# Storing the output with 32 indirect scatters from POOL in place of eight direct stores from SP

## Chip, core and metric

The kernel runs on one core of a Trainium2 chip. The metric is device time in microseconds of that core. The kernel before was timed three times: 711.29, 712.69 and 715.35 us; the median is 712.69 us.

## What is computed

Two layers of gated cross-attention with a mixture-of-experts block behind each, over 32 sequences of 128 tokens of width 128. Cut to what matters:

```python
x = x + tanh(g_xattn[0]) * L0_xattn(layernorm(x), ctx)   # x is (32, 128, 128), float32
x = x + tanh(g_ffn[0])   * L0_ffn(layernorm(x))          # 8 experts, top 2
x = x + tanh(g_xattn[1]) * L1_xattn(layernorm(x), ctx)   # 16 heads, biases, masked keys
x = x + tanh(g_ffn[1])   * L1_ffn(layernorm(x))          # 8 routed experts and a shared one, hidden width 96
return x
```

The change touches only how the last x leaves the chip.

## The kernel before

The 4096 tokens are 32 tiles of 128 tokens (NB = 32), taken in eight groups of four tiles (TG = 4, NG = 8). All of x stays in SBUF in `x_all` (128 partitions, 32 tiles, 128 columns of float32), and every stage adds its result to it. Four stages follow one another, named a to d after their buffers: attention of layer 0, experts of layer 0, attention of layer 1, experts of layer 1. Each engine has a program of its own, written by hand; the parts of one engine are collected in a list (`sp_parts`, `pool_parts` and so on) and run one after the other. Order between engines is kept by semaphores alone.

Stage d, the last one, runs group by group. For each group PE makes seven chunks of hidden columns (`up`, L1636 for the router weights spread over the columns; every product is three matmuls, L414 to L416, of high and low parts), ACT takes the SiLU (L1693), DVE multiplies (L1741) and scales (L1748), ACT and DVE split the result into a high and a low part (`act_high` L901, `dve_low` L907), and PE multiplies back (`down`). PE stays three chunks ahead with `up` (LAG = 3). When a group's seven chunks are through, ACT copies the sum (`act_y`, L911), PE transposes it (`pe_y`, L916) and DVE adds it to `x_all` (`dve_residual`, L922), which raises the semaphore `xd.res` by one. `dve_place` (L884, L885) is a pair of small copies per group that prepare the router weights.

The output is stored by SP, in `sp_d`, the last of SP's parts: a loop over the eight groups that waits for `xd.res` to reach the group's number and then issues one direct store of the group's four tiles (L1811; 256 KB, 512 rows of 512 bytes in the output). Two semaphores, `s_out[0]` and `s_out[1]`, count the landed stores of even and odd groups; SP waits for both after the loop. POOL has no part in stage d: its last work is the layer norm of stage c (`pool_c`).

Of the kernel before, what the change touches and what calls it, by code (L numbers as in the profile page):

```python
# [25 lines left out]
BF16 = mybir.dt.bfloat16  # L26
F16 = mybir.dt.float16
U8 = mybir.dt.uint8
ALU = mybir.AluOpType
ACT = mybir.ActivationFunctionType  # L30
AX = mybir.AxisListType

P = 128
D = 128
NB = 32
TG = 4
NG = NB // TG
# [117 lines left out]
def flamingo_kernel(nc, x, ctxT, mask, gates, ident_in, rank_in, weights, wq0, wk0, wv0T,  # L155
# [5 lines left out]
    def sb(name, shape, dt=F32):  # L161
        return scope[0].enter_context(nc.sbuf_tensor(name, shape, dt))
# [7 lines left out]
    def sem(name):  # L170
        return ctx.enter_context(nc.semaphore(name))

    with ctx:
# [4 lines left out]
        x_all = sb("x_all", [P, NB, D])  # L178
# [39 lines left out]
        eb1 = sb("eb1", [P, E])  # L218
        mask_u8 = sb("mask_u8", [P, S2], U8)
        mask_f = sb("mask_f", [P, SK])  # L220
# [31 lines left out]
        s_m0e = sem("m0_copied")  # L252
        s_out = [sem("out_stored0"), sem("out_stored1")]
        s_route = sem("routing_done")
        s_rchain = sem("routing_chain")
        s_re = sem("routing_exp")
        s_ract = sem("routing_act")
# [13 lines left out]
        sp_parts, act_parts, dve_parts, pe_parts, pool_parts = [], [], [], [], []  # L271
# [3 lines left out]
        def wait_apart(eng, s, value):  # L275
# [7 lines left out]
            else:  # L283
                eng.tensor_tensor(spare_q[:], half_neg[0:1, 0:1], half_neg[0:1, 0:1], ALU.add)


        class LayerNorm:
# [39 lines left out]
            def pool_rstd(self, q, g):  # L327
# [3 lines left out]
                link = Link(q, self.pchain, g, 1)  # L331
                link(q.tensor_scalar(ve[:, p, :], m[:, p, :, 1], EPS, None, ALU.add))
                q.tensor_tensor(rs[:, p, :], ve[:, p, :], half_neg[:], ALU.pow).then_inc(self.rstd_ready, 1)

            def dve_norm(self, v, g):
# [3 lines left out]
                for t in range(TG):  # L339
                    ins = v.tensor_scalar(xo[:, p, t, :], x_all[:, g.tile(t), :], m[:, p, t, 0:1],  # L340
                                          rs[:, p, t:t + 1], ALU.subtract, ALU.mult)
                ins.then_inc(self.xn_ready, 1)

            def pool_norm(self, q, g):
# [3 lines left out]
                q.tensor_tensor(xo[:, p], x_all[:, g.tiles(), :],  # L348
                                m[:, p, :, 0:1].broadcast_to([P, TG, D]), ALU.subtract).then_inc(self.centred, 1)
                q.wait_ge(self.rstd_ready, g.at(1, 1))  # L350
                q.wait_ge(self.centred, g.at(1, 1))
                q.tensor_tensor(xo[:, p], xo[:, p], rs[:, p, :].unsqueeze(2).broadcast_to([P, TG, D]),
                                ALU.mult).then_inc(self.xn_ready, 1)

# [346 lines left out]
        class Route:  # L701
# [9 lines left out]
            def link(self, v, ins):  # L711
                Route.links += 1
                ins.then_inc(s_rchain, 1)
                v.wait_ge(s_rchain, Route.links)
# [877 lines left out]
        def pool_clear(q_):  # L1592
# [15 lines left out]
        B = dict(hr=sb("d_hr", [P, 2, HC, GT]), hs=sb("d_hs", [P, 2, 1, GT]),  # L1608
                 hh=sb("d_hh", [P, 2, 1, GT], F32R), hl=sb("d_hl", [P, 2, 1, GT], F32R),
                 y=sb("d_y", [P, 2, GT]))  # L1610
        xd = ExpertPass("d", FC, B["y"])
        sg = B["hr"]
        d_silu, d_mul = sem("d_silu_done"), sem("d_product_done")
# [188 lines left out]
            pipeline3(v, step)  # L1802
        dve_parts.append(dve_d)

        def sp_d(sp):
            ov = out.rearrange("b p d -> p b d")
            with sp.Fori(0, NG // 2) as i:
                for c in range(2):
                    g = Group(i, c)
                    sp.wait_ge(xd.res, g.at(1, 1))  # L1810
                    sp.dma_start(ov[:, g.tiles(), :], x_all[:, g.tiles(), :]).then_inc(s_out[c], 16)  # L1811
            for c in range(2):
                sp.wait_ge(s_out[c], 16 * (NG // 2))
        sp_parts.append(sp_d)

        d_first["dve"] = dve_gate

# [106 lines left out]
```

## Time and profile before

| | |
|---|---|
| median of three timed runs | 712.69 us (711.29 to 715.35) |
| profiled execution, first to last instruction (its span) | 713.0 us |
| profiled execution against the median | 0.3 us longer |
| PE busy | 636.3 us, 89% of the span |
| DVE busy | 541.7 us, 76% |
| ACT busy | 428.6 us, 60% |
| POOL busy | 119.0 us, 17% |
| DMA | 29.38 MB, mean 41 GB/s |

The profiled execution's own time is the span that the trace gives, 713.0 us. Busy time counts arithmetic, not waiting, and not the instructions that issue a DMA; those stand in the rows as SPq, the queue of SP. A matmul's end is modelled, so consecutive matmuls overlap in the rows. The releaser of a wait is inferred from the semaphores.

### The profile page before, as it was taken

What the parts mean: (1) busy time and instruction counts of PE and PEld (TensorE: products, weight loads), DVE (VectorE), ACT (ScalarE), POOL (GpSimd) and SP (SyncE); (2) the same over time, 40 slices, a digit from 0 to 9 for tenths busy, and PEclk for the clock granted to TensorE, in tenths of its full rate; (3) what the DMA queues carried; (4) which work ended last, traced back from release to release, by engine and by line L of the source; (5) the groups of instructions that cost most, each with busy time, mean ns of one, the idle gap of its engine ahead of it and who ended that gap; (6) DMA issues with size and microseconds to landing.
All of it is one profiled execution on the core that took longest, in us unless ns stands there. A gap on an engine that the chain in (4) does not pass through costs nothing.

```text
span 713.0 us, 12515 instructions
## 1 busy us (share of the span) xinstructions
PE 636.3 (89%) x4078; PEld 499.7 (70%) x4078; DVE 541.7 (76%) x1235; ACT 428.6 (60%) x667; POOL 119.0 (17%) x143
## 2 busy tenths in 40 slices
PE   4766876999999999998599999999997799999996
PEld 3655664778778778776477767777765667788884
DVE  1666566889889879877578787787787569988885
ACT  3353331877777777775277776776775265555553
POOL 4756440110000000000500222022022100000000
PEclk9697655999999999999699999999999699999999
DMA  4422000000000000010244223323400000000000
GB/s 157 122 90 83 32 11 0 1 0 1 2 0 0 0 0 0 0 53 29 70 106 129 81 73 106 101 69 87 118 2 1 0 1 8 24 16 15 15 16 29
DMA packets 23708, 29.38 MB, mean 41 GB/s; under 512 B 3313, under 2 KB 17522, under 8 KB 23666
## 3 DMA queue, kind: packets, MB, share of 16 engines
q1 hardware_dynamic: 23666, 28.84, 14.0%
q8 instruction: 23, 0.38, 0.2%
q14 instruction: 19, 0.16, 0.1%
HBM read 19.99 MB, written 8.85 MB: 40 GB/s over the span
## 4 chain that ended last, share of the span: by engine, by line
PE 72%; DVE 15%; ACT 4%; issue 4%; POOL 2%; DMA 1%; SPq 0%; DVEq 0%; POOLq 0%; ACTq 0%
PE psum L414 13%; PE psum L416 13%; PE psum L415 13%; PE psum L1290 5%; PE psum L1305 3%; DVE c_mx L1461 3%; PE psum L1280 2%; DVE c_sm L1467 2%; PE psum L362 2%; PE psum L557 2%; PE psum L1281 2%; PE psum L957 2%; PE psum L1636 2%; PE psum L576 1%; PE psum L1330 1%
## 5 line engine op out<-in xcount | busy, mean ns | idle before, releaser
L414 PE MATMUL psum<-xh,w_hi 128*128 (+1 forms) x248 | 102.6, 414 | 0.4 <-ACT b_hr L1023 0.4
L1402 ACT ACTIVATE c_pt<-psum 77x512 f32<-77x512 f32 x128 | 74.7, 586 | 46.9 <-PE psum L1290 46.9
L415 PE MATMUL psum<-xl,w_hi 128*128 (+1 forms) x248 | 99.1, 400 | 0.0
L416 PE MATMUL psum<-xh,w_lo 128*128 (+1 forms) x248 | 98.9, 399 | 0.0
L1023 ACT ACTIVATE b_hr<-psum,b1s 128x512 f32<-128x512 f32 x128 | 80.8, 685 | 15.6 <-PE psum L416 15.5
L907 DVE TENSOR_TENSOR b_hl<-b_hs,b_hh 128x1024 fp32r<-128x1024 f32 x64 | 78.2, 1221 | 15.5 <-ACT b_hh L901 15.5
L1083 DVE TENSOR_TENSOR b_hs<-b_hr,psum 128x1024 f32<-128x1024 f32 x64 | 77.8, 1215 | 14.6 <-ACT b_hr L1023 13.0
L901 ACT ACTIVATE b_hh<-b_hs 128x1024 fp32r<-128x1024 f32 x64 | 67.9, 1061 | 33.2 <-PE psum L416 33.1
L1290 PE MATMUL psum<-ident,c_pf 128*77 128x128 f32 x512 | 74.8, 283 | 0.3 <-ACT c_pt L1402 0.3
L1290 PEld LDWEIGHTS psum<-ident,c_pf 128*77 128x77 f32 x512 | 58.3, 150 | 14.7 <-issue 10.2
L1461 DVE TENSOR_REDUCE c_mx<-psum 128x8 f32<-128x616 f32 x64 | 50.9, 795 | 18.9 <-PE psum L1281 18.5
L1407 ACT ACTIVATE c_pf<-c_sm,zero_col,exp_scale 128x616 f32<-128x616 f32 x64 | 57.4, 896 | 11.9 <-DVE c_sm L1467 11.7
L1467 DVE TENSOR_TENSOR c_sm<-psum,c_mx 128x616 f32<-128x616 f32 x64 | 51.2, 800 | 6.5
L414 PEld LDWEIGHTS psum<-xh,w_hi 128*128 128x128 f32 x248 | 47.8, 193 | 11.0 <-ACT b_hr L1023 0.9
L416 PEld LDWEIGHTS psum<-xh,w_lo 128*128 128x128 f32 x248 | 47.2, 190 | 11.5
L415 PEld LDWEIGHTS psum<-xl,w_hi 128*128 128x128 f32 x248 | 47.6, 192 | 9.4
L1693 ACT ACTIVATE d_hr<-psum 128x512 f32<-128x512 f32 x56 | 33.5, 598 | 33.2 <-PE psum L416 33.0
L1280 PE MATMUL psum<-mask_bf,ident_bf 128*128 128x312 bf16 x128 | 39.4, 314 | 15.2 <-DVE c_sm L1467 12.8
L901 ACT ACTIVATE d_hh<-d_hs 128x512 fp32r<-128x512 f32 x56 | 35.4, 632 | 29.0 <-DVE d_hs L1748 17.5
L414 PE MATMUL psum<-b_hh,w_hi 128*128 128x512 f32 x128 | 51.1, 399 | 0.9 <-DVE b_hl L907 0.9
L416 PE MATMUL psum<-b_hh,w_lo 128*128 128x512 f32 x128 | 50.6, 396 | 0.0
L415 PE MATMUL psum<-b_hl,w_hi 128*128 128x512 f32 x128 | 50.4, 394 | 0.0
(208 smaller groups left out, 1251.2 us busy)
## 6 DMA issues: line engine op xcount, KB each, us to landing
w_hi<-c_q_spread SPq DMA_DIRECT2D x24, 256.0 KB
stage<-in_weights SPq DMA_DIRECT2D x8, 576.0 KB, 4.0
c_q_spread<-w_hi SPq DMA_DIRECT2D x7, 512.0 KB, 3.1
ctxg<-in_ctxT SPq DMA_DIRECT2D x16, 156.0 KB, 4.3
c_k_spread<-w_lo SPq DMA_DIRECT2D x8, 312.0 KB, 2.2
x_all<-in_x SPq DMA_DIRECT2D x8, 256.0 KB, 2.9
out_dram<-x_all SPq DMA_DIRECT2D x8, 256.0 KB, 2.3
c_kb<-c_k_spread SPq DMA_DIRECT2D x48, 39.0 KB
```

The costliest lines, as they stand in the source:

```text
L414: pe.matmul(o, wh, h, start=start, stop=False)
L415: pe.matmul(o, wh, l, start=False, stop=False)
L416: return pe.matmul(o, wl, h, start=False, stop=stop)
L901: a_.activation(*self.high(q), ACT.Copy).then_inc(self.hi_done, 1)
L907: v.tensor_tensor(o, i0, i1, ALU.subtract).then_inc(self.lo_done, 1)
L1023: ins = a_.activation(Bb["hr"][:, q, c, :], Z[q][c], ACT.Relu, bias=b1s[:, e, c:c + 1])
L1083: v.tensor_tensor(Bb["hs"][:, q, :, :], Bb["hr"][:, q, :, :], SBC[q].unsqueeze(1).broadcast_to([P, HC, GT]), ALU.mult).then_inc(xb.scaled, 1)
L1290: ins = pe.transpose(bank[2 + q % 2][0:S2, j * P:(j + 1) * P], pf1[:, h % 2, (q % 2) * HQ + j, :], ident[:])
L1402: a_.activation(pt[:, q % NC4, :], bank[2 + q % 2][0:S2, :], ACT.Copy).then_inc(pt_done, 1)
L1407: a_.activation(pf1[:, h % 2, :, :], sm1[:, h % 2, :, :], ACT.Exp, bias=zero_col[:, 0:1], scale=exp_scale[:, 0:1]).then_inc(s1_exp, 1)
L1461: v.tensor_reduce(mm, s, AX.X, ALU.max).then_inc(s1_max, 1)
L1467: v.tensor_tensor(sm1[:, h % 2, :, :].rearrange("p (k j) s -> p k j s", k=2), s, mm.unsqueeze(3).broadcast_to([P, 2, HQ, S2]), ALU.subtrac ...
```

## The change

SP's part `sp_d` is gone, and POOL gets a part `pool_d` as the last of its own. It waits for the first residual, writes a table of row numbers with one IOTA (`row_of`, 128 partitions by 32 columns of int32; entry (p, t) is 128 t + p), waits for that, and then goes through the 32 tiles: ahead of every fourth one it waits for the group's residual, and for each tile it issues one indirect DMA that scatters the tile's 128 rows of 512 bytes (64 KB in all) to the rows of the output whose numbers stand in column t of the table. `s_out` is now counted by even and odd tiles, and POOL waits for both at the end. Bytes, rows and their places in the output are the same.

```diff
+        s_rows = sem("rows_numbered")
...
+        row_of = sb("d_row_of", [P, NB], I32)
...
-        def sp_d(sp):
-            ov = out.rearrange("b p d -> p b d")
-            with sp.Fori(0, NG // 2) as i:
-                for c in range(2):
-                    g = Group(i, c)
-                    sp.wait_ge(xd.res, g.at(1, 1))
-                    sp.dma_start(ov[:, g.tiles(), :], x_all[:, g.tiles(), :]).then_inc(s_out[c], 16)
+        def pool_d(q):
+            rows = out.rearrange("b p d -> (b p) d")
+            q.wait_ge(xd.res, 1)
+            q.iota(row_of[:], [[P, NB]], base=0, channel_multiplier=1).then_inc(s_rows, 1)
+            q.wait_ge(s_rows, 1)
+            for t in range(NB):
+                if t % TG == 0:
+                    q.wait_ge(xd.res, t // TG + 1)
+                q.indirect_dma_start(out=rows, out_offset=bass.IndirectOffsetOnAxis(ap=row_of[:, t:t + 1], axis=0),
+                                     in_=x_all[:, t, :], in_offset=None).then_inc(s_out[t % 2], 16)
             for c in range(2):
-                sp.wait_ge(s_out[c], 16 * (NG // 2))
-        sp_parts.append(sp_d)
+                q.wait_ge(s_out[c], 16 * (NB // 2))
+        pool_parts.append(pool_d)
```

On SP, at the end of the program before the change, the loop over the groups of stage d stands behind the loop of stage c (d_residual_done is the semaphore `xd.res`):

```order
L1237 DMA w_hi<-c_q_spread 32x4x512 x2
L117 REGISTER_ALU
L117 COMPARE_AND_BRANCH
L1807 UNCONDITIONAL_BRANCH
L1807 ISA
L1811 ISA [waits d_residual_done]
L1811 DMA out_dram<-x_all 128x4x128
L1810 REGISTER_ALU
```

After the change SP's program ends with the loop of stage c. On POOL, at the end of the changed program (its line numbers), the scatters stand behind the last layer norm of stage c:

```order
L334 TENSOR_SCALAR vpe<-mv 128x4 [waits c_ln_stats_ready]
L335 TENSOR_TENSOR rstd<-vpe,half_neg 128x4 [waits c_ln_pool_chain]
L350 TENSOR_TENSOR xn<-x_all,mv 128x512
L354 TENSOR_TENSOR xn<-xn,rstd 128x512 [waits c_ln_centred,c_ln_rstd_ready]
L1811 IOTA d_row_of 128x32 [waits d_residual_done]
L1816 DMA out_dram<-x_all,d_row_of 4096x128 [waits d_residual_done,rows_numbered]
L1816 DMA out_dram<-x_all,d_row_of 4096x128 x3
L1816 DMA out_dram<-x_all,d_row_of 4096x128 [waits d_residual_done]
```

The last two of these rows repeat, one wait and four scatters for each group, until 32 scatters are issued. The instructions of PE, DVE and ACT stand in the same order as before.

## Rows read from the trace of the kernel before

**Rows 1.** The page, part 1: busy time, share of the span, instructions.
```profile
PE 636.3 (89%) x4078; PEld 499.7 (70%) x4078; DVE 541.7 (76%) x1235; ACT 428.6 (60%) x667; POOL 119.0 (17%) x143
```
**Rows 2.** Windows from one store of stage d to the next; first row names the columns.
```profile
core 0: us, PE busy (x) PEld busy (x) DVE busy (x) ACT busy (x) POOL busy (x), PEclk, DMA share, GB/s
604.70:621.50 16.80, 16.80 (x77) 13.26 (x76) 15.89 (x35) 9.11 (x16) 0.00 (x0) 1.00 0.06 16
...
655.40:672.50 17.10, 17.10 (x80) 13.91 (x79) 14.38 (x26) 9.52 (x17) 0.00 (x0) 1.00 0.05 15
...
710.27:713.00 2.73, 0.00 (x0) 0.00 (x0) 0.00 (x0) 0.00 (x0) 0.00 (x0) 0.50 0.32 96
```
**Rows 3.** Chain of waits, its end: start us, us, what.
```profile
707.97 0.61 ACT d_y L911
...
708.71 0.64 PE psum L916 x4
...
709.38 0.69 DVE x_all L922
```
**Rows 4.** Line L1811, SP's stores: duration ns min/median/max, first and last start.
```profile
L1811 SPq DMA_DIRECT2D out_dram<-x_all x8: 378/379/425, 604.7 to 710.3; - x8
...
DMA to landing us min/median/max: 2.3/2.3/3.3
```
**Rows 5.** Timeline of SP, the last two stores: start us, us, what.
```profile
706.24 0.38 SPq L1811 DMA_DIRECT2D out_dram<-x_all  x1
...
710.27 0.38 SPq L1811 DMA_DIRECT2D out_dram<-x_all  x1
```
**Rows 6.** Fine windows over the last store, columns as in Rows 2.
```profile
710.50:711.00 0.50, 0.00 (x0) 0.00 (x0) 0.00 (x0) 0.00 (x0) 0.00 (x0) 0.50 0.00 0
711.00:711.50 0.50, 0.00 (x0) 0.00 (x0) 0.00 (x0) 0.00 (x0) 0.00 (x0) 0.50 0.56 170
711.50:712.00 0.50, 0.00 (x0) 0.00 (x0) 0.00 (x0) 0.00 (x0) 0.00 (x0) 0.50 0.95 289
712.00:712.20 0.20, 0.00 (x0) 0.00 (x0) 0.00 (x0) 0.00 (x0) 0.00 (x0) 0.50 0.58 164
```
**Rows 7.** DMA issues: queue, count, KB each, median us from issue to landing.
```profile
w_wq<-in_wq SPq DMA_DIRECT2D x1, 64.0 KB, 1.8
...
ident<-in_ident_in SPq DMA_DIRECT2D x1, 64.0 KB, 2.1
```
**Rows 8.** POOL's groups: operands, count, busy us, mean ns, idle before.
```profile
L333 POOL TENSOR_TENSOR rstd<-vpe,half_neg 128x4 f32<-128x4 f32 x32 | 33.2, 1037 | 2.7
...
L490 POOL TENSOR_TENSOR w_lo<-stage,w_hi 128x1152 fp32r<-128x1152 f32 x4 | 10.5, 2620 | 2.1 <-ACT w_hi L485 2.1
...
L332 POOL TENSOR_SCALAR vpe<-mv 128x4 f32<-128x4 f32 x32 | 7.5, 234 | 163.8 <-DVE mv L324 98.0 <-DVE mv L311 65.8
...
L1914 POOL MEMSET const-float32-0.0<- 128x1 f32 x1 | 0.1, 98 | 0.2 <-issue 0.2
```
**Rows 9.** Line L686, a small DVE operation of stage a: ns min/median/max.
```profile
L686 DVE TENSOR_SCALAR a_rg<-a_ri,tg x8: 229/972/1101, 18.7 to 103.7; 128x4 f32<-128x4 f32 x8
```
**Rows 10.** Timeline of POOL in stage a, 41 to 43 us.
```profile
41.22 1.04 POOL L348 TENSOR_TENSOR xn<-x_all,mv 128x512 f32<-128x512 f32 x1
```
**Rows 11.** Timeline of DVE in the same stretch.
```profile
41.44 0.85 DVE L686 TENSOR_SCALAR a_rg<-a_ri,tg 128x4 f32<-128x4 f32 x1
```
**Rows 12.** Timeline of DVE in stage d, behind the residual of 671.58.
```profile
671.58 0.68 DVE L922 TENSOR_TENSOR x_all<-psum,x_all 128x512 f32 x1
...
673.00 0.69 DVE L907 TENSOR_TENSOR d_hl<-d_hs,d_hh 128x512 fp32r<-128x512 f32 x1
...
674.20 0.17 DVE L884 COPY ss<-sc_h 128x32 f32 x1
...
675.05 0.69 DVE L907 TENSOR_TENSOR d_hl<-d_hs,d_hh 128x512 fp32r<-128x512 f32 x1
```

More of the change, by code:

```diff
@@ L28 @@
 U8 = mybir.dt.uint8
+I32 = mybir.dt.int32
 ALU = mybir.AluOpType
```

## Prediction

> **What bounds the kernel now.** I read the page first. PE is busy for 89% of the span and POOL for 17% [rows 1], so the question is not how much work POOL gets but whether it gets it where something waits. Next come the windows of stage d, cut at the moments at which SP stores a group [rows 2]. The reader is to see three things there. PE is busy in the whole of each 17 us window, so PE sets the pace. DVE is busy for 14.4 us of 17.1, which leaves it 2.7 us per group, but for 15.9 of 16.8 in the first window, where routing runs beside it. And POOL is idle in every one. So six of the eight stores lie under 17 us of PE work that doesn't depend on them. Only the end is bare: in the last 2.7 us no engine works, and what runs is the last store.
>
> The chain of waits ends with ACT's copy, PE's transposes and the last residual on DVE, from 709.38 for 0.69 us, to 710.07 [rows 3]. SP's rows give the rest [rows 4, 5]: the last store is issued at 710.27 and lands 2.3 us later, at 712.57; the span ends at 713.0, so 0.4 us lie behind the landing. One more thing in the timeline of SP matters: the store of the group before starts at 706.24, only 4.03 us ahead of the last one, where other groups are some 17 us apart.
>
> **The change part by part.** *Removed from SP:* eight stores with their waits and loop. Seven of them hide; with the last one goes its issue and landing, which the scatters have to replace. SP has nothing behind them, so nothing comes earlier there.
>
> *IOTA and first scatters on POOL.* Nothing is queued behind POOL's wait: stage d has no other POOL work, and no engine waits for POOL there. IOTA and any first-time cost lie between 604.7 and the second group's store at 621.5, a cover of 16.8 us [rows 2]. I cost them at nothing. Without that cover they would be worth what IOTA takes, by POOL's rows between 0.1 and 2.6 us [rows 8].
>
> *Scatters of groups 0 to 5.* Four per group, each a POOL instruction that has to make the addresses of 128 rows; call its time D. Four fit into 17 us as long as D is below 4.2 us, so they hide under PE, provided they don't slow DVE (a rival below). Their 64 KB transfers replace the 256 KB one at an equal sum; DMA is at 5 or 6% in these windows.
>
> *Scatters of groups 6 and 7.* Here they are exposed. Group 6's residual lets POOL start at about 706.24, where SP starts now; group 7's at 710.27. Four scatters take 4 D. If 4 D is above 4.03 us, that is D above 1.01, group 7 queues behind group 6, and the last scatter leaves POOL at 706.24 + 8 D. If D is smaller it leaves at 710.27 + 4 D.
>
> *The size of D.* No indirect DMA stands in the trace, so I bound it with POOL's own rows [rows 8]. From below: 0.10 us, a fill of one column on 128 partitions, an instruction that does next to nothing. From above: 2.62 us, a subtraction of 1152 columns. SP's issue of 512 rows takes 0.38 us [rows 4], but on another engine. The nearest rows are the two that handle a few values on each of 128 partitions: 0.23 us for one cheap operation on 128x4, and 1.04 us for the power on the same 128x4, the costliest work per value that POOL does here. A scatter fetches one number per partition and does per row work that no wide operation can share. I take the sum of the two, D = 1.27 us: a fetch like the cheap one and row work like the costly one. This is an estimate.
>
> *Landing.* From the end of SP's issue to the landing it is 2.3 - 0.38 = 1.9 us now. The bytes move from about 711.0 to 712.15 [rows 6], 1.15 us for 256 KB; the last scatter has a quarter, so it can save 0.86 us and land in 1.05. Loads of 64 KB land 1.8 and 2.1 us after their issue began [rows 7], some 1.4 to 1.7 after it ended if it takes SP the same 0.38 us. Bounds 1.05 and 1.9; I take 1.4, the near end of the 64 KB rows. Behind it stays 0.4 us.
>
> *Sum.* 706.24 + 8 x 1.27 = 716.40; + 1.4 + 0.4 = 718.2, against a span of 713.0: 5.2 us more. The span is 0.3 us above the median of the runs shown, 712.69, so the forecast for the median is **717.9 us**, 0.7% slower. With D at its ends: 0.10 us gives 710.27 + 0.4 + 1.05 + 0.4 = 712.1, that is 711.8 on the median, a gain of 0.9, because the smaller last transfer lands earlier; 2.62 us gives 706.24 + 20.96 + 1.8 = 729.0, or 728.7. About 0.5%, 3.6 us, is what a measurement of this kernel can tell from no change; on the median this line is at 716.25, which takes D = 1.06.
>
> A rule weighs against this. The rows show that a 256 KB store's transfer takes 1.15 us of the 2.3 us to its landing, so the larger half is not bytes [rows 4, 6]. The Trainium skill, DMA: Bandwidth & Descriptors, section Anatomy of one DMA, says that a DMA issued from POOL has a fixed cost of about 2.0 us, most of it the receipt of the last write, and that descriptor generation is small until many descriptors have been issued. By that page four short scatters would overlap and only one fixed cost would show: 710.27 + 2.15 + 0.4 = 712.8, no change. The trace can't decide it, since POOL issues no DMA before; its mechanism is the first rival.
>
> **The rivals.**
>
> 1. *Not slower: POOL makes the rows of a scatter fast.* Place: the last four scatters. It decides at D = 1.06, below which the sum stays under the 0.5% line; below 1.01 group 6 has also cleared POOL when group 7 comes. For it: SP issues 512 rows in 0.38 us, and POOL's plain operations on 128x4 take 0.23 us. Against it: POOL's work per value is slow in the power's row. With D = 0.5 the last scatter leaves at 710.27 + 2.0, and the end is 712.27 + 1.4 + 0.4 = 714.1, or 713.8 on the median, 0.15% more. The Trainium skill's page named above speaks for this case.
>
> 2. *The scatters hold up DVE.* In stage a there is a small DVE operation on 128x4 that takes 229 ns at best and 972 in the median [rows 9]. At 41.44 it takes 0.85 us and ends at 42.29, just when POOL's two-input operation, from 41.22 for 1.04 us, ends at 42.26 [rows 10, 11]. So POOL can hold a DVE operation until it is done. In the 5.1 us after a residual, in which a group's four scatters would run, DVE has two or three low parts (two inputs from SBUF) and two small copies [rows 12]. If three of these wait for a scatter's end, for the mean half of 1.27 us up to the whole, DVE loses 1.9 to 3.8 us per group and has 2.7 to spare, or 0.9 in the first window. That gives between 0 and 1.1 us per group on PE, up to 2.9 in the first: with 1.1 in five groups and 2.9 in one, 8.4 us, at most; 717.9 + 8.4 = 726.3, and half of that as the middle, 722.1. Against it: the scatter's own input on POOL's side is one number per partition, while the operations that hold DVE up read 512 columns twice, and most of DVE's work in stage d takes one input from PSUM. The Trainium skill, SBUF — State Buffer, section Who interferes with whom, says that DVE with two SBUF inputs contends with a POOL instruction that reads SBUF, and DVE's two-port copies with any POOL instruction. The trace agrees for the small operation, 972 ns in place of 229; for a scatter no run shows it yet.
>
> 3. *A scatter is long,* D above 2.2 us, as when each row number is fetched on its own: 706.24 + 8 x 2.62 + 1.8 = 729.0, or 728.7. Above 4.2 us the queue would grow from the second group on. For it: POOL takes 2.62 us where it works through 1152 columns; against it: 128 rows are far fewer values.
>
> **How the numbers follow.** Forecast, D from 1.06 to 2.2: 0.55. Rival 1: 0.25. Rival 2: 0.12. Rival 3: 0.08. The forecast's own range goes from 716.3 to 706.24 + 17.6 + 1.8 - 0.3 = 725.3. The range for 8 in 10 reaches below to D = 0.6 with a landing of 1.05 us, 710.27 + 2.4 + 1.05 + 0.4 - 0.3 = 713.8, and above to 726.5, which takes in rival 2 at its price; left out are rival 3, the lower part of rival 1 and what of rival 2 goes on top of a long D. Slower by over 0.5%: 0.55 + 0.12 + 0.08 = 0.75, less 0.01 for the spread of the runs. Within 0.5%: rival 1, 0.25. Faster by over 0.5% would need 709.1 us, before the last residual is even done: 0.01.
>
> **What would show it.** Right: POOL's rows show eight scatters back to back from about 706.2 to 716.4, each near 1.3 us, the last residual still ends near 710.1, and all of the lost time lies behind it. The scatters of groups 0 to 5 fill about 5 us of each 17 us window, and PE stays at 17 of 17. Rival 1 shows in scatters below 1.06 us and a POOL that waits for group 7. Rival 2 shows in low parts and copies longer than 0.69 and 0.17 us, and a last residual later than 710.1. Rival 3 shows in the scatter's duration itself. What would prove the sum wrong while the sign holds: a landing outside 1.05 to 1.9 us, or more than 0.4 us behind it.

## Result: slower by about 1.1 to 1.4%

The changed kernel takes 724.16 us in the median of four runs (722.61 to 725.17), the kernel before 713.15 us (711.29 to 715.35); the record's ratio of these runs is 1.0136, with a 95% interval of 1.0102 to 1.0171 (the two medians alone give 1.0154). A second, longer comparison, with 7 runs of the change and 22 of the kernel before, gives 1.0117 (1.0082 to 1.0152). The forecast was 717.9 us in a range of 713.8 to 726.5, and slower. The direction and the place were right; the loss behind the last residual is 8.0 us and not 5.2, and nearly all of the difference is one term that the sum put at 0.4 us: what passes behind the last landing.

Two things of measure first. In every run that lists both, the timed time is 1.8 us longer than the span (725.17 against 723.4 here), so the 713.0 us span of the kernel before stands for a run of about 714.8, which is 2.1 us above the median of its runs, and not 0.3. And the moment of the last residual wanders from run to run. Both drop out if a run is read from the end of its last residual to the end of its span; I call that the tail. Before, it is 713.0 - 710.07 = 2.9 us [rows 3]. After, it is 10.95 us, and the difference is the 8.0.

The page of the changed kernel, part 1 and, of the DMA queues, the row of POOL's (packets, MB, share of the 16 DMA engines' time); it now carries the whole output:

```profile
span 723.4 us, 12506 instructions
...
PE 641.5 (89%) x4078; PEld 504.3 (70%) x4078; DVE 542.1 (75%) x1235; ACT 428.7 (59%) x667; POOL 151.2 (21%) x176
...
q0 software_dynamic: 1024, 2.10, 0.8%
```

POOL has 32.2 us more to do than before [rows 1], but its share of the span doesn't say what they cost: what counts is where they lie. The scatter's line, with ns min/median/max and first and last start, and the time to its landing:

```profile
L1816 POOL DMA_INDIRECT out_dram<-x_all,d_row_of x32: 952/958/1477, 607.7 to 718.0; - x32
...
DMA to landing us min/median/max: 2.2/2.2/2.8
```

Windows of stage d, cut at the same moments as in [rows 2] (us, busy time and count of PE, PEld, DVE, ACT, POOL, then PE's clock, DMA share, GB/s):

```profile
604.70:621.50 16.80, 16.80 (x77) 13.25 (x76) 16.18 (x36) 9.02 (x16) 4.51 (x5) 1.00 0.05 16
...
655.40:672.50 17.10, 17.10 (x80) 13.91 (x79) 14.28 (x25) 9.57 (x17) 3.97 (x4) 1.00 0.04 15
```

PE is still busy in the whole of each window, with about 4 us of scatters beside it. Now the end. DVE's and POOL's timelines (start us, us, what, idle before and its releaser):

```profile
707.71 0.68 DVE L924 TENSOR_TENSOR x_all<-psum,x_all 128x512 f32<-128x512 f32 x1
708.59 0.69 DVE L909 TENSOR_TENSOR d_hl<-d_hs,d_hh 128x512 fp32r<-128x512 f32 x1 [0.19 <-ACT d_hh L903]
711.73 0.69 DVE L924 TENSOR_TENSOR x_all<-psum,x_all 128x512 f32<-128x512 f32 x1 [2.46 <-PE psum L918]
```

```profile
708.67 1.44 POOL L1816 DMA_INDIRECT out_dram<-x_all,d_row_of  x1 [11.93 <-DVE x_all L924]
710.41 0.96 POOL L1816 DMA_INDIRECT out_dram<-x_all,d_row_of  x1 [0.30 <-issue]
...
716.72 0.96 POOL L1816 DMA_INDIRECT out_dram<-x_all,d_row_of  x1 [0.30 <-issue]
717.99 0.96 POOL L1816 DMA_INDIRECT out_dram<-x_all,d_row_of  x1 [0.30 <-issue]
```

Eight scatters back to back, 1.26 us from start to start, the first 1.44 us long. When group 7's residual is done at 712.42, POOL is in its third scatter of group 6. The last scatter leaves POOL at 718.95 and lands at 717.99 + 2.2 = 720.2. Then 3.2 us more pass before the span ends at 723.4. The rows of the line that leaves the block (L174) say what they are:

```profile
L174 POOLq COMPARE_BRANCH  x1: 41/41/41, 720.3 to 720.3; - x1
L174 POOLq DRAIN  x1: 2686/2686/2686, 720.5 to 720.5; - x1
L174 SPq EVENT_SEMAPHORE  x1: 17/17/17, 723.3 to 723.3; - x1
```

COMPARE_BRANCH stands where POOL is past its last wait, the one for the landing. Each engine has one DRAIN row on this line, when its program is over, and then they meet: their EVENT_SEMAPHORE rows stand together at 723.2 to 723.3. The other engines' drains are done by 712.8; POOL's takes 2.686 us and all others wait for it. The same place in the kernel before:

```profile
L173 POOLq DRAIN  x1: 1137/1137/1137, 567.0 to 567.0; - x1
...
L173 SPq DRAIN  x1: 7/7/7, 712.8 to 712.8; - x1
```

There the last drain is SP's, 7 ns. POOL's, long before, waits for POOL's last operation (567.02 for 1.04 us) and ends 0.08 us behind it.

### The profile page after: what moved, and what is told of

Same layout as the page of the kernel before. It is cut to its first block, busy times and chain, and to the rows that moved or that the text cites. A ratio compares the mean times of both kernels' runs of the same rounds, so it can differ in the third digit from the quotient of the medians.

```text
span 723.4 us, 12506 instructions
## 1 busy us (share of the span) xinstructions
PE 641.5 (89%) x4078; PEld 504.3 (70%) x4078; DVE 542.1 (75%) x1235; ACT 428.7 (59%) x667; POOL 151.2 (21%) x176
## 3 DMA queue, kind: packets, MB, share of 16 engines
q0 software_dynamic: 1024, 2.10, 0.8%
## 4 chain that ended last, share of the span: by engine, by line
PE 72%; DVE 15%; issue 4%; ACT 4%; POOL 3%; DMA 0%; DVEq 0%; SPq 0%; ACTq 0%; POOLq 0%
PE psum L416 13%; PE psum L418 13%; PE psum L417 13%; PE psum L1292 5%; PE psum L1307 3%; DVE c_mx L1463 3%; PE psum L364 3%; PE psum L1282 2%; DVE c_sm L1469 2%; PE psum L559 2%; PE psum L1283 2%; PE psum L959 2%; PE psum L1639 2%; PE psum L602 2%; PE psum L578 1%
## 5 line engine op out<-in xcount | busy, mean ns | idle before, releaser
L416 PEld LDWEIGHTS psum<-xh,w_hi 128*128 128x128 f32 x248 | 47.8, 193 | 10.9 <-ACT b_hr L1025 0.9
L286 POOL TENSOR_TENSOR spare_q<-half_neg 1x1 f32<-1x1 f32 x18 | 3.4, 186 | 249.1 <-DVE mv L313 167.6
L418 PEld LDWEIGHTS psum<-xh,w_lo 128*128 128x128 f32 x248 | 47.2, 190 | 11.4
```

The source lines that it names most:

```text
L416: pe.matmul(o, wh, h, start=start, stop=False)
L418: return pe.matmul(o, wl, h, start=False, stop=stop)
```

## The experiments

What was to be told apart: whether the whole loss stands behind the last residual; what makes the drain long; what a scatter's price goes by; whether the queue of group 6 counts; and why one scatter took 1.44 us. The theory from these rows: eight scatters at 1.26 us from group 6's residual on, a landing of 1.25 us, and POOL's drain.

**sp_last_two.** SP stores groups 6 and 7, POOL scatters the rest.

```diff
+ for g in range(6, NG): sp.wait_ge(xd.res, g + 1); sp.dma_start(...)      # SP
- for t in range(NB):
+ for t in range(24):                                                     # POOL
```

> Groups 0 to 5 are scattered by POOL as in the change, groups 6 and 7 stored by SP as before; POOL waits for its own 24 scatters. Theory (the loss is only what stands behind group 6's residual: eight scatters at 1.26 us each, the landing, and POOL's drain of 2.69 us): the drain now lies at about 700 us beside PE, the end from the last residual to the end of the span is 2.9 us as before, time within 0.3% of the kernel before. Rival 1 (scatters beside DVE cost PE time): the last residual comes later by 2 us or more and the time is 0.3% or more above. Rival 2 (any program with scatters from POOL pays an exit at its very end): the tail is 5.6 us and the time 2.7 us above before.

Measured: 0.9999 of the kernel before (0.9975 to 1.0023). Its last residual and POOL's drain:

```profile
710.31 0.69 DVE L925 TENSOR_TENSOR x_all<-psum,x_all 128x512 f32<-128x512 f32 x1 [2.46 <-PE psum L919]
```

```profile
L174 POOLq DRAIN  x1: 2032/2032/2032, 696.8 to 696.8; - x1
```

The span is 713.8 us, so the tail is 2.8 us. 24 scatters beside PE cost nothing, and a drain at 697 costs nothing either. Both rivals fall. A number here wasn't expected: the drain takes 2.03 us and not 2.69.

**sp_waits.** The scatters as in the change, but SP waits for their landing.

```diff
- for c in range(2): q.wait_ge(s_out[c], 16 * (NB // 2))     # POOL
+ for c in range(2): sp.wait_ge(s_out[c], 16 * (NB // 2))    # SP
```

> All 32 scatters as in the change, but SP, not POOL, waits for their landing at the end, so that POOL's drain may start when the last scatter leaves POOL. Theory A (the drain is a fixed 2.7 us of POOL's own): it runs beside the landing, ends 2.7 us behind the last scatter's end, and the tail from the last residual's end falls from 10.95 to about 9.6 us, the time from 724.2 to about 722.8. Theory B (the drain waits until POOL's transfers are done and then takes its 2.7 us): the drain is longer, 3.9 us, tail about 10.8 us, time as with the change. Theory C (the drain itself costs nothing and POOL's wait was the cost): tail 8.2 us.

Measured: 1.0079 (1.0048 to 1.0110).

```profile
718.40 0.95 POOL L1816 DMA_INDIRECT out_dram<-x_all,d_row_of  x1 [0.30 <-issue]
```

```profile
L174 SPq COMPARE_BRANCH  x1: 38/38/38, 720.7 to 720.7; - x1
...
L174 POOLq DRAIN  x1: 9149/9149/9149, 712.9 to 712.9; - x1
```

The drain is now given out at 712.9 and waits in POOL's queue behind the scatters; it ends at 722.1, 2.7 us behind the last scatter's end at 719.35. The span is 722.3, the last residual ended at 712.85: tail 9.45 us, as theory A has it (9.6). The drain starts when POOL is free and doesn't wait for the transfers; beside them it is 1.5 us cheaper than behind them.

**iota_last.** SP stores all groups; POOL waits for them and then makes the table of row numbers, which nothing uses.

> All eight stores by SP as before; POOL then waits for their landing and makes the table of row numbers as the last work of the program, with no DMA from POOL. Theory (the 2.69 us drain comes with POOL's DMAs): the drain behind IOTA takes below 0.5 us, tail from the last residual's end about 3.7 us in place of 2.94. Rival (POOL's drain costs 2.7 us whenever POOL is the last engine): tail about 6.3 us.

```profile
L174 POOLq DRAIN  x1: 53/53/53, 710.0 to 710.0; - x1
```

The last residual ends at 707.23 and the span is 710.3: tail 3.1 us. POOL as the last engine costs next to nothing; its DMAs make the drain long.

**half_rows.** Two scatters of 64 rows for each tile, 64 in all.

```diff
+ for h in range(2):
+     s = slice(h * 64, (h + 1) * 64)
-     ... ap=row_of[:, t:t + 1] ... in_=x_all[:, t, :]
+     ... ap=row_of[0:64, h, t:t + 1] ... in_=x_all[s, t, :]
```

> Each scatter is cut in two of 64 rows, 64 scatters in all (two tables of row numbers). Theory (a scatter's 1.26 us is a fixed price of an instruction): pitch 1.26 us again, sixteen scatters at the end take 20.2 us, tail from the last residual's end about 21 us, time about 734. Rival (the price goes by rows): 0.48 us and the 0.30 between, pitch 0.78, sixteen take 12.5 us, tail about 13.3 us, time about 726.5.

```profile
L1819 POOL DMA_INDIRECT out_dram<-x_all,d_row_of x64: 887/892/1396, 607.7 to 727.1; - x64
```

```profile
L174 POOLq DRAIN  x1: 5299/5299/5299, 729.5 to 729.5; - x1
```

Half the rows take 0.892 in place of 0.958 us. So 64 rows are worth 0.066 us, about 1 ns each, and if the price is a straight line in the rows, some 0.83 us of a scatter are fixed, with 0.30 us to the next on top. The rival with a price by rows falls. The last residual ended at 712.47, the span is 735.0: tail 22.5 us, where the theory said 21, because the drain grew too, to 5.3 us. Three drains now lie on a line: (2.686 - 2.032) / 8 = 0.082 us per scatter from 24 to 32, (5.299 - 2.686) / 32 = 0.082 from 32 to 64. The next expectations were made with that.

**change_again.** The change once more, unedited, for the ratio against many runs of the kernel before.

> The change once more, as it stands. Theory (what it costs stands wholly behind the last residual): tail from the last residual's end to the end of the span 10.9 us against 2.9 before, so 8.0 us or 1.1% more, wherever the last residual falls; the moment of the last residual differs from run to run by some 2 us as it does in the kernel before. Rival (the scatters also delay the stages before the end): the ratio is 1.0136 or more with the tail unchanged.

Measured: 1.0117 (1.0082 to 1.0152). The last residual ends at 715.49, 3 us later than in the profile above, and the span is 726.4: tail 10.9 us. What moves is the part ahead of the end, and it does so before any store. The first low part of stage b (start us) in the kernel before, in the change, in its repeat, and in iota_last:

```profile
129.20 1.22 DVE L907 TENSOR_TENSOR b_hl<-b_hs,b_hh 128x1024 fp32r<-128x1024 f32 x1
```

```profile
131.50 1.22 DVE L909 TENSOR_TENSOR b_hl<-b_hs,b_hh 128x1024 fp32r<-128x1024 f32 x1
```

```profile
134.53 1.22 DVE L909 TENSOR_TENSOR b_hl<-b_hs,b_hh 128x1024 fp32r<-128x1024 f32 x1
```

```profile
126.25 1.22 DVE L909 TENSOR_TENSOR b_hl<-b_hs,b_hh 128x1024 fp32r<-128x1024 f32 x1
```

From there to the end of the last residual it is 580.87, 580.92, 580.96 and 580.98 us. Everything from stage b to the last residual takes the same time to 0.1 us with and without scatters in these four; over all twelve traces of this case it is 580.84 to 581.08. The wandering sits in the first 130 us, where the programs are the same; what causes it there no run here asks.

**scatter_last_two.** SP stores groups 0 to 5, POOL scatters groups 6 and 7 only.

```diff
+ for g in range(NG - 2): sp.wait_ge(xd.res, g + 1); sp.dma_start(...)     # SP
- for t in range(NB):
+ for t in range(NB - 2 * TG, NB):                                        # POOL
```

> The mirror of the run with SP at the end: SP stores groups 0 to 5 directly, POOL scatters only groups 6 and 7, eight scatters. Theory (POOL's drain grows by 0.082 us with each scatter of the whole program: 2.03 us after 24, 2.69 after 32, 5.30 after 64): drain 0.72 us, tail from the last residual's end about 9.0 us, up to 9.6 if the first scatter of the program is slower, time 0.9% above before. Rival 1 (the drain is a fixed price near 2.7 us, and the other two numbers have another reason): drain 2.7, tail 11 us. Rival 2 (the first 24 scatters cost time too): the ratio falls well below 1.008.

Measured: 1.0089 (1.0054 to 1.0125).

```profile
L174 POOLq DRAIN  x1: 726/726/726, 721.0 to 721.0; - x1
```

The drain was expected at 0.72 us. Tail 721.9 - 712.54 = 9.4 us. A fixed drain falls. The drain is 1.96 us shorter than the change's and the tail only 1.6 us. The first scatter, now POOL's first DMA, comes late:

```profile
709.41 1.21 POOL L1826 DMA_INDIRECT out_dram<-x_all,d_row_of  x1 [102.28 <-DVE x_all L925]
```

It starts 0.93 us behind the residual of 708.48, where the change's starts 0.28 us behind, and takes 1.21 us in place of 1.44, so some 0.4 us of the saving go there. In the changed kernel POOL's first scatter (607.74, 1.48 us) lies in group 0, under PE.

**sp_last_one.** Groups 0 to 6 by POOL, group 7 by SP (24 becomes 28 in the first edit).

> Groups 0 to 6 scattered by POOL (28 scatters), group 7 stored by SP. Theory: group 6's four scatters leave POOL 1.5 us behind the last residual's end, land 1.25 us later, then POOL's drain takes 0.07 + 28 x 0.082 = 2.36 us; tail about 5.5 us in place of 2.9, time 0.35% above before; SP's own store has landed at 2.5 us and decides nothing. Rival (the scatters' queue alone decides, the drain not): tail about 3.2 us.

Measured: 1.0049 (1.0019 to 1.0079). SP has its landing, and POOL drains:

```profile
L174 SPq COMPARE_BRANCH  x1: 38/38/38, 712.0 to 712.0; - x1
...
L174 POOLq DRAIN  x1: 2359/2359/2359, 712.6 to 712.6; - x1
```

2.36 us, as expected; the last residual ended at 709.59, the span is 715.2: tail 5.6 us. Even with SP storing the last group the tail is 2.7 us longer than before: POOL is past its own last landing 0.5 us later than SP, and then drains for 2.36 us.

**pool_direct.** Eight direct stores of 256 KB from POOL, no table.

```diff
+ q.dma_start(ov[:, g * TG:(g + 1) * TG, :], x_all[:, g * TG:(g + 1) * TG, :]).then_inc(s_out[g % 2], 16)
```

> Eight direct stores of 256 KB as before, but issued by POOL, no indirect DMA and no IOTA. Theory (a DMA from POOL has a fixed price near 0.8 us, about 0.001 us for each row, 0.3 us to the next, and 0.082 us in the drain): a store takes about 1.4 us on POOL, group 7 finds POOL free, drain 0.7 us, tail about 5 us, time 0.3% above before. Rival (POOL's price goes by rows, four times a scatter's): a store takes about 3.8 us, group 7 follows group 6, tail about 9 us, 0.85% above.

Measured: 1.0003 (0.9974 to 1.0031).

```profile
L1812 POOL DMA_DIRECT2D out_dram<-x_all x8: 750/752/1000, 607.0 to 712.6; - x8
...
DMA to landing us min/median/max: 2.7/2.7/3.0
```

```profile
L174 POOLq DRAIN  x1: 726/726/726, 715.5 to 715.5; - x1
```

The price was a miss: 512 rows in 0.75 us, not 1.4, so a direct store costs POOL less than a scatter of 128 rows and the 1 ns per row doesn't carry over. The first store takes 1.00 us; POOL's first DMA is longer here too, by 0.25 us. The drain is that of eight scatters to the nanosecond: it goes by DMAs, not by rows or bytes. Tail 716.5 - 712.29 = 4.2 us, 1.3 us more than before, which the timing can't tell from nothing.

**sp_six.** SP stores group 6 alone, so that POOL is free when group 7 comes.

```diff
+ if t // TG == NG - 2: continue                                          # POOL
+ sp.wait_ge(xd.res, NG - 1); sp.dma_start(...)                           # SP, group 6
```

> Group 6 alone is stored by SP; POOL scatters the seven others, 28 scatters. Theory (group 7's scatters queue behind group 6's): POOL is free at the last residual, its first scatter starts 0.27 us behind it, four take 4 x 1.26 us, landing 1.25, drain 2.36 us: tail 9.1 us in place of 10.9, time 0.85% above before. Rival (the queue doesn't matter, the last four scatters set the end in either case): tail 10.6 us, only the drain's 0.33 us less.

Measured: 1.0080 (1.0050 to 1.0110).

```profile
712.21 0.96 POOL L1819 DMA_INDIRECT out_dram<-x_all,d_row_of  x1 [15.96 <-DVE x_all L925]
...
715.99 0.96 POOL L1819 DMA_INDIRECT out_dram<-x_all,d_row_of  x1 [0.30 <-issue]
```

```profile
L174 POOLq DRAIN  x1: 2359/2359/2359, 718.5 to 718.5; - x1
```

The last residual ended at 711.93; the first scatter starts 0.28 us later; the tail is 721.1 - 711.93 = 9.2 us (9.1 expected). 1.75 us less than with the change, of which 0.33 is the shorter drain: group 6's queue is worth 1.4 us. In this are the 0.48 us by which its first scatter was long (1.44 for 0.96 us), the subject of the next run.

**pool_pause.** A fill of 1024 columns on POOL ahead of group 6's first scatter.

```diff
+ if t == NB - 2 * TG: q.memset(pause[:], 0.0)
```

> The change with one fill of 1024 columns on POOL (some 0.95 us) ahead of group 6's first scatter, so that this scatter starts behind DVE's low part and not during it. Theory (a scatter that starts while DVE runs an operation with two inputs from SBUF is held until that ends: 1.44 us in place of 0.96): the first scatter takes 0.96 us and the tail grows by 0.5 us to 11.4 us, not by 0.95. Rival (the first scatter of group 6 is slow for another reason): 1.44 us again, tail 11.9 us.

```profile
711.14 0.69 DVE L909 TENSOR_TENSOR d_hl<-d_hs,d_hh 128x512 fp32r<-128x512 f32 x1 [0.20 <-ACT d_hh L903]
```

```profile
711.01 0.95 POOL L1818 MEMSET d_pause<- 128x1024 f32 x1 [11.72 <-DVE x_all L924]
712.12 0.96 POOL L1819 DMA_INDIRECT out_dram<-x_all,d_row_of  x1 [0.16 <-issue]
```

Behind DVE's low part the first scatter takes 0.96 us. Tail 726.4 - 715.00 = 11.4 us, as expected: 0.95 us of new work cost 0.45, since 0.48 of waiting went. So a scatter that starts while this operation runs is held by it; in the changed kernel it started 0.08 us behind the operation's start. How long it is held goes by what is left of the operation. In the changed kernel 0.61 us were left, and the scatter took 0.48 us longer; at 659.02, 0.27 us were left, and it took 1.10 us, 0.14 longer. In half_rows 0.42, 0.56 and 0.62 us left gave 0.30, 0.44 and 0.50 us more (615.38, 628.82, 699.22). Each time it is 0.12 or 0.13 us less than was left. Two scatters of the changed kernel, at 643.18 and 677.41, start 0.02 us behind a low part's start and aren't held; there the low part takes 0.74 us. A direct store isn't either: in pool_direct group 6's starts 0.10 us into the same operation and takes 0.75 us like the others:

```profile
708.44 0.69 DVE L909 TENSOR_TENSOR d_hl<-d_hs,d_hh 128x512 fp32r<-128x512 f32 x1 [0.20 <-ACT d_hh L903]
```

```profile
708.54 0.75 POOL L1812 DMA_DIRECT2D out_dram<-x_all  x1 [15.91 <-DVE x_all L924]
```

| kernel | DMAs from POOL | tail, us | POOL's drain, us | ratio |
|---|---|---|---|---|
| before | 0 | 2.9 | 1.137, at 567, beside POOL's last operation | 1 |
| iota_last | 0 | 3.1 | 0.053 | one run |
| pool_direct | 8 direct | 4.2 | 0.726 | 1.0003 |
| scatter_last_two | 8 | 9.4 | 0.726 | 1.0089 |
| sp_last_two | 24 | 2.8 | 2.032, at 697 | 0.9999 |
| sp_last_one | 28 | 5.6 | 2.359 | 1.0049 |
| sp_six | 28 | 9.2 | 2.359 | 1.0080 |
| sp_waits | 32 | 9.45 | 2.7, beside the landing | 1.0079 |
| change, twice | 32 | 10.95 and 10.9 | 2.686 | 1.0136, 1.0117 |
| pool_pause | 32 | 11.4 | 2.686 | one run |
| half_rows | 64 | 22.5 | 5.299 | one run |

No version beats the kernel before. Two match it within their interval: sp_last_two, which leaves groups 6 and 7 to SP and drains POOL early, and pool_direct, which has one store of 0.75 us and a short drain behind the last residual. Eight DMAs from POOL aren't enough by themselves: scatter_last_two has eight as well and is 0.9% slower.

## Why the prediction was right, and where it missed

The sign, the place of the loss and the queue were right for the reasons given. That the median of 724.16 us lies within the stated range is in part luck: the upper end was set by rival 2 and by a long D, and neither came, while the term that did add to the loss isn't among them.

*What is removed, and groups 0 to 5.* Right: the first low part of stage b and the last residual are 580.9 us apart in either kernel, and sp_last_two is at 0.9999. What hides them is 17 us of PE per group against 5 us of scatters.

*D.* I took 1.27 us for a scatter as POOL is blocked by it. It is 0.958 us and 0.30 us to the next, 1.26. That is luck: the sum took two rows of plain operations, and half_rows shows that most of the price is fixed and only about 0.13 us goes by rows. The sum's two parts are not what a scatter consists of, and the sign "each near 1.3 us" isn't in the scatters' rows, only in the time from start to start.

*Queue of groups 6 and 7.* Right: group 7 finds POOL in group 6's third scatter, and sp_six takes the 1.4 us back. From the start of the eight to the last one's end it is 10.28 us, against 10.16 in the sum; the last 0.30 us drops out and the held first scatter adds 0.48.

*Landing.* 1.25 us behind the scatter's end, 1.4 in the sum, inside its bounds.

*Behind the landing.* This is the step that failed: "Behind it stays 0.4 us". It was carried over from a program whose last engine is SP. With POOL as the last one it is 3.2 us, 2.69 of them the drain. The prediction had named this as a sign that its sum is wrong, more than 0.4 us behind the landing; it had no term for an engine's drain, which the trace of before held only as a row that ends at 568 and said nothing about DMAs. With the terms as measured, start 0.08 us later, eight scatters 0.12, landing -0.15, behind it 2.77: 2.8 us more than 5.2, the 8.0 of the tails. The median moved by 11.0 us; the rest of that fits the wandering start, as the first comparison has only four runs of each kernel and the one with 22 runs of the kernel before gives 0.0117 x 716.4 = 8.4.

*Rival 1* fell by 0.2 us: it needed D below 1.06, and the scatter alone is 0.96. Half of its sign did appear, scatters below 1.06 us; the other half, a POOL that waits for group 7, didn't, because of the 0.30 us between two scatters. The Trainium skill, DMA: Bandwidth & Descriptors, section Anatomy of one DMA, has the fixed part at about 2.0 us; the trace agrees with that for one scatter, 2.2 us from its start to its landing. That descriptor generation is small can be set beside the price of a row here, about 1 ns. But what the prediction worked out from that page, four scatters that overlap so that one fixed cost shows, doesn't hold: four cost 4 x 1.26 us on POOL, one after the other, and the measurement decides.

*Rival 2* is there, but without a price. Some small copies are held until the scatter beside them ends. One starts at 625.68 and takes 0.37 in place of 0.17 us, to 626.05, while the scatter ran from 625.11 to 626.07:

```profile
625.68 0.37 DVE L887 COPY ss<-sc_l 128x32 f32 x1
```

Others aren't: the copy at 642.40 takes 0.17 us in a scatter from 641.91 to 642.87. In the changed kernel ten copies start inside a scatter, and three of them are held (625.68, 659.81, 659.90). The low parts aren't held when they start inside a scatter (692.54 for 0.68 us, the scatter from 691.99 to 692.95; all eleven such low parts take 0.68 or 0.69 us); where the scatter starts inside a low part, the scatter waits, as pool_pause shows. Here the Trainium skill, SBUF — State Buffer, section Who interferes with whom, agrees for some of the copies, and for the low part in one of two orders. DVE had the 0.2 us to spare, so PE never saw it; I had given this rival up to 8.4 us.

*Rival 3* fell with the scatter's 0.96 us.

## What to carry to other kernels

Price a DMA from POOL three times: what POOL spends on it, what queues behind it, and what it adds to POOL's drain at the end of the program, 0.08 us each here. The first two hide under another engine's work and the third only when POOL is done early. So in a program like this the last transfers belong to a queue of another engine, and POOL should be through well before them. When a change makes a different engine the last one, the time behind the last landing has to be worked out anew and not carried over.

## What was not expected of the hardware

POOL's drain goes by the number of DMAs that POOL has issued in the program: 0.053 us after none, 0.726 after eight, direct or indirect, 2.032 after 24, 2.359 after 28, 2.686 after 32, 5.299 after 64, which is 0.07 us and 0.082 us for each. It ran beside the transfers in sp_waits, so it isn't a wait for their data. What POOL does in it is open: no run here looks inside it or lets it come twice.
